# Three expert-row buffers instead of eight, roundings and weight splits moved to GpSimd, and a head sum cut in two

## The chip, the cores and the metric

The kernel runs on one core of one Trainium2 chip. The metric is the device time of the whole program in microseconds (us), shown as the median of the runs. PE is TensorE (PEld its weight load), DVE is VectorE, ACT is ScalarE, POOL is GpSimd and SP is SyncE, which here issues most of the DMAs.

## The reference, cut to what matters

Two decoder layers over 32 sequences of 56 tokens of width 128 (1,792 tokens), with a context of 1,500 rows for each sequence. The change touches the last two stages of the second layer, cross attention with 16 heads of 8 channels, and a mixture of 8 experts of width 512 with a capacity of 560 tokens each, beside a shared expert:

```python
# L1_xattn: H = 16 heads, D_K = 8, keys and values from the context
scores = jnp.einsum('bhqd,bhkd->bhqk', q, k) / jnp.sqrt(jnp.float32(D_K))
attn = jax.nn.softmax(scores, axis=-1)
ctx = jnp.einsum('bhqk,bhkd->bhqd', attn, v)
# L1_ffn: top-2 of E = 8 experts, capacity 560
expert_in = jnp.einsum('nec,nh->ech', dispatch, x)
hmid = jax.nn.silu(jnp.einsum('ech,ehf->ecf', expert_in, w1) + b1[:, None, :])
expert_out = jnp.einsum('ecf,efh->ech', hmid, w2) + b2[:, None, :]
y = jnp.einsum('nec,ech->nh', combine, expert_out)
shared = jax.nn.silu(x @ sw1 + sb1) @ sw2 + sb2
out = y + SHARED_SCALE * shared
```

## The kernel before

Stages follow one another: `begin`, retention and context attention, `experts0`, `causal_attention`, `head_attention`, `experts1`. Each engine has its own program; semaphores order them.

`head_attention` is pipelined over the 32 sequences, one item each, in three phases (keys, maxima, sums). For each item PE does 21 matmuls that find the largest score of each row (`peak`, L1751; m counts them), 48 score matmuls (`score`, L1770), 96 weighing matmuls of attention with values (`weigh`, L1761), 12 value projections (`values`, L1781) and one `sum_weights` (L1737). `weigh` has a column of ones beside the eight channels of each head, so row 9i+8 of a 32-row group holds the sum of the weights of head i of three; the fourth head of the group is in a second half, in rows 0 to 8. `sum_weights` multiplies both halves, 112 columns, by one matrix `spread_sum`, which spreads the sums over the rows. ACT turns them into reciprocals (`invert`, L1872 and L1874), and DVE multiplies (`divide`, L1989). On DVE, `divide` and `pick` (L1978 to L1983) stand between the maxima m=3 and m=4 (L2006).

`experts1` first routes the tokens: 28 indirect DMAs from POOL (L2245) write token rows into `slot_rows` in HBM, ordered by expert. When all have landed SP loads the rows of all eight experts into eight buffers `rows0` to `rows7` (L2203). An expert e (0 to 7) is then done on PE in this order:

```python
up_part(e, 0); down_part(e - 1, 2); up_part(e, 1); turn(e + 1); down_part(e - 1, 3)
up_part(e, 2); down_part(e, 0); up_part(e, 3); turn_out(e - 1); down_part(e, 1)
```

Each part is six matmuls of 128x280 (`three`, L2138 to L2140, twice). A value is cut into a rounded high part and the remainder, and three products stand for one. `turn(e)` transposes the rows of expert e (L2303), `turn_out` its result (L2313). ACT applies silu (L2431, `made`), then rounds it (`round_up`, L2422, `high_act`); DVE makes the remainder (L2491, `low`). DVE keeps the result (`keep_sums` L2497, `keep_out` L2503, `out_kept`), and POOL sends it by five indirect DMAs an expert (`send`, L2251, `out_sent`) to `token_rows` in HBM. The slot's token number, by which it is sent, is a column of the same `rows` buffer. POOL's program in this part is nothing but the eight `send`s.

Weights come in nine sets (0 is the shared expert's) through three raw buffers. `split` (POOL) or `cast` (ACT, L2398) with `rest` (DVE, L2466) cuts each set into high and low; there are six places for the result. Sets 0 to 2 are cut by POOL, 3 to 5 by ACT and DVE during the shared expert, 6 to 8 by ACT and DVE during experts 1 to 3 and 2 to 4. When all is sent, SP loads the rows back by token (L2211), PE joins the two experts of each token (L2368), and the output is stored.

Of the kernel before, what the change touches and what calls it, by code (L numbers as in the profile page):

```python
# [7 lines left out]
F32 = mybir.dt.float32  # L8
F32R = mybir.dt.float32r
ALU = mybir.AluOpType  # L10
# [13 lines left out]
E, F = 8, 512  # L24
# [12 lines left out]
def constants():  # L37
# [35 lines left out]
    out["spread_sum"] = ((p[:, None] // 32 == p[None] // 32) & (nine[:, None] == 9 * of[None] + 8)) * 1.0  # L73
    out["minus_ident"] = -np.eye(128)
# [1562 lines left out]
def head_attention(g):  # L1637
# [13 lines left out]
    with ExitStack() as ctx:  # L1651
# [37 lines left out]
        with nc.Block() as block:  # L1689
# [32 lines left out]
            def _(pe):  # L1722
# [236 lines left out]
            def _(dve):  # L1959
# [7 lines left out]
                v.memset(g.bank(PV), 1.0).then_inc(cleared, 1)  # L1967
# [175 lines left out]
def experts1(g):  # L2143
# [9 lines left out]
    with ExitStack() as ctx:  # L2153
# [7 lines left out]
        rows = [sb(f"rows{e}", [PART, 5, XW]) for e in range(E)]  # L2161
# [14 lines left out]
        rows_in = [sem(f"rows_in{e}") for e in range(E)]  # L2176
        turned, e_high, e_low, up, made, high_act, low, down, biased_out, turned_out, out_kept, lots_made = (
            sem(n) for n in ("turned", "e_high", "e_low", "up", "made", "high_act", "low", "down", "biased_out",
# [6 lines left out]
        f128 = lambda f: slice(f * 128, f * 128 + 128)  # L2185

# [3 lines left out]
        with nc.Block() as block:  # L2190
            @block.sync
            def _(sp):
                for s in range(N):
                    if s >= RAWS:
                        sp.wait_ge(w_low[s - RAWS], 2)
                    sp.dma_start(raw[s % RAWS][:, 0, :], g.d["Mw1"][s]).then_inc(raw_in[s % RAWS], 16)
                    sp.dma_start(raw[s % RAWS][:, 1, :].rearrange("p (f d) -> p f d", d=D), g.d["Mw2"][s].rearrange("(f p) d -> p f d", p=128)).then_inc(raw_in[s % RAWS], 16)
                    if s == 0:
                        sp.dma_start(b1[:], g.d["Mb1"].rearrange("e p f -> p e f")).then_inc(biases_in, 16)
                    if s == SETS - 1:  # L2200
                        sp.wait_ge(sent_all, 16 * 2 * TT)
                        for e in range(E):
                            sp.dma_start(rows[e][:], g.slot_rows[e * CAPACITY:(e + 1) * CAPACITY].rearrange("(n p) c -> p n c", p=PART)).then_inc(rows_in[e], 16)  # L2203
                for e in range(E):
                    sp.wait_ge(out_sent[e], 16 * 5)
                for i, (a, b) in enumerate(GROUPS):
                    if i >= 2:
                        sp.wait_ge(joined, i - 1)
                    for k in range(2):
                        source = g.token_rows[k * NT + a * 128:k * NT + b * 128].rearrange("(t p) d -> p t d", p=128)  # L2210
                        sp.dma_start(back[i % 2][:, k, 0:b - a, :], source).then_inc(back_in[i % 2], 16)  # L2211
                for i, (a, b) in enumerate(GROUPS):
                    sp.wait_ge(added, i + 1)
                    sp.dma_start(g.out[:, a * 128:b * 128], g.xt[:, a * 128:b * 128]).then_inc(stored, 16)
                sp.wait_ge(stored, 16 * len(GROUPS))

            @block.gpsimd
            def _(pool):
                def split(s):
                    pool.wait_ge(raw_in[s % RAWS], 32 * (s // RAWS + 1))  # L2220
                    for k in range(2):
                        pool.sem_inc(rounding, 1)
# [25 lines left out]
                def send(e):  # L2248
                    pool.wait_ge(out_kept, e + 1)
                    for n in range(5):  # L2250
                        nc.gpsimd.indirect_dma_start(out=g.token_rows, out_offset=bass.IndirectOffsetOnAxis(ap=rows[e][:, n, D:D + 1].bitcast(mybir.dt.int32), axis=0),  # L2251
                                                     in_=ow[e % 2][:, n, :], in_offset=None, bounds_check=2 * NT - 1, oob_is_err=False).then_inc(out_sent[e], 16)

                for e in range(E):
                    send(e)

            @block.tensor
            def _(pe):
# [37 lines left out]
                def turn(e):  # L2296
                    pe.wait_ge(rows_in[e], 16)
# [4 lines left out]
                    for n in range(5):  # L2302
                        mm = nc.tensor.transpose(g.ps[:, 2:4, :].rearrange("p a b -> p (a b)")[:, n * PART if n < 4 else 512:(n * PART if n < 4 else 512) + PART],  # L2303
                                                 rows[e][:, n, 0:D], c_["ident"][0:PART, 0:PART])
# [26 lines left out]
                def down_part(e, f):  # L2331
# [3 lines left out]
                    pe.wait_ge(high_act, n + 1)  # L2335
# [37 lines left out]
            def _(act):  # L2373
# [19 lines left out]
                def cast(s):  # L2393
                    act.wait_ge(raw_in[s % RAWS], 32 * (s // RAWS + 1))
                    if s >= SETS:
                        act.wait_ge(down, FT * (s - SETS)) if s > SETS else act.wait_ge(down0, UN)
                    for k in range(2):
                        nc.scalar.copy(wh[s % SETS][:, k, :], raw[s % RAWS][:, k, :]).then_inc(w_high[s], 1)  # L2398
# [19 lines left out]
                def round_up(n):  # L2418
                    act.wait_ge(made, n + 1)
                    if n >= FT:  # L2420
                        act.wait_ge(down, n + 1 - FT)
                    nc.scalar.copy(ring(hh, n), ring(hf, n)).then_inc(high_act, 1)  # L2422

                keep_high(0)
                for e in range(E):
                    for f in range(FT):
# [10 lines left out]
                        if f == 3 and 1 <= e <= 3:  # L2437
                            cast(SETS + e - 1)
# [3 lines left out]
            def _(dve):  # L2442
# [20 lines left out]
                def rest(s):  # L2463
                    for k in range(2):
                        dve.wait_ge(w_high[s], k + 1)
                        v.tensor_tensor(wl[s % SETS][:, k, :], raw[s % RAWS][:, k, :], wh[s % SETS][:, k, :].bitcast(F32), ALU.subtract).then_inc(w_low[s], 1)  # L2466
# [20 lines left out]
                def remainder(n):  # L2487
                    dve.wait_ge(high_act, n + 1)
# [17 lines left out]
                for e in range(E):  # L2506
# [11 lines left out]
                    if 2 <= e <= 4:  # L2518
                        rest(SETS + e - 2)
# [104 lines left out]
```

## Time and profile before

| | us |
|---|---|
| median of 3 runs (lowest, highest) | 1608.42 (1605.55, 1613.86) |
| time of the profiled execution | 1613.86 |
| its span | 1611.9 |
| PE busy, share of the span | 1453.4, 90% |
| DVE busy | 1037.6, 64% |
| ACT busy | 827.6, 51% |
| POOL busy | 672.4, 42% |

The profiled execution lies 5.4 us above the median, and its time 2.0 us above its span. The shares are averages over stages of different kinds. In the head attention (about 680 to 1420 us) PE hardly rests; in the experts (1497 to 1583 us) it has short gaps; at the end of the program it waits for transfers.

### The profile page before, as it was taken

The page shows a single profiled execution, that of the slowest core. Times are in us where ns is not written, and L with a number is a line of the kernel's source. Part 1 is how long each engine was busy: PE and PEld are TensorE (multiplying, and loading weights), DVE is VectorE, ACT ScalarE, POOL GpSimd, SP SyncE. Part 2 cuts the span into 40 slices and gives each one's busy share as a digit, 9 for nine tenths or more (in the row PEclk, how much of TensorE's full clock was granted, in tenths as well). Part 3 has the DMA queues.
Part 4 walks back from the last instruction along what each step waited for, and adds up shares of the span by engine and source line. Part 5 has one row for each costly group of instructions (what it writes and reads, how often), then busy time and mean ns, then how long its engine had stood idle before and what let it go on. Part 6 is the DMA issues. An engine that isn't in the chain of part 4 may idle for free. (4 is left out here: it accounts for less than half of the span.)

```text
span 1611.9 us, 43113 instructions
## 1 busy us (share of the span) xinstructions
PE 1453.4 (90%) x16061; PEld 1116.6 (69%) x16061; DVE 1037.6 (64%) x1692; ACT 827.6 (51%) x1297; POOL 672.4 (42%) x732
## 2 busy tenths in 40 slices
PE   7988899989999987679999999999999999985684
PEld 4445676679999656357777777777777777764583
DVE  4334545668788559467777777777777777535362
ACT  5553333432222337436666666666666666654461
POOL 2300000477787546444433444334443344147263
PEclk9879999999999999789999999999999999987797
DMA  2064984131110320285556655666556655331402
GB/s 78 23 173 136 241 240 131 40 110 63 65 42 23 55 51 2 61 199 116 129 141 153 136 129 127 143 153 134 129 127 143 153 133 129 83 80 38 110 25 85
DMA packets 72884, 174.36 MB, mean 108 GB/s; under 512 B 14989, under 2 KB 44286, under 8 KB 72800
## 3 DMA queue, kind: packets, MB, share of 16 engines
q1 hardware_dynamic: 67936, 157.72, 40.1%
q10 hardware_dynamic: 2688, 11.78, 2.5%
q0 software_dynamic: 2176, 3.71, 0.7%
q8 instruction: 57, 0.93, 0.2%
q14 instruction: 27, 0.22, 0.0%
HBM read 87.58 MB, written 9.56 MB: 60 GB/s over the span
## 5 line engine op out<-in xcount | busy, mean ns | idle before, releaser
L2006 DVE TENSOR_REDUCE hat_tops<-banks 128x1 f32<-128x500 f32 x672 | 439.3, 676 | 153.1 <-PE banks L1751 153.0
L1879 ACT ACTIVATE hat_pb<-banks 125x896 f32<-125x896 f32 x384 | 340.3, 916 | 226.5 <-PE banks L1770 222.7
L1751 PE MATMUL banks<-hat_kh,hat_qm 128*128 128x500 f32 x672 | 298.1, 462 | 5.7 <-DVE hat_tops L2006 3.5
L1770 PEld LDWEIGHTS banks<-hat_q,hat_k 128*125 128x125 f32 x1536 | 219.8, 189 | 74.8 <-issue 32.4
L1770 PE MATMUL banks<-hat_q,hat_k 128*125 128x224 f32 x1536 | 250.8, 286 | 16.2 <-ACT hat_pb L1879 9.2
L1948 POOL CAST hat_kh<-hat_kf 128x500 fp32r<-128x500 f32 x96 | 58.5, 609 | 404.3 <-ACT hat_kf L1892 388.3
L1761 PE MATMUL banks<-hat_pb,hat_vs 125*27 125x168 f32 (+1 forms) x6144 | 166.9, 261 | 0.1
L1761 PEld LDWEIGHTS banks<-hat_pb,hat_vs 125*27 125x27 f32 (+1 forms) x6144 | 132.2, 98 | 43.9 <-issue 24.4
L1751 PEld LDWEIGHTS banks<-hat_kh,hat_qm 128*128 128x128 f32 x672 | 127.8, 192 | 47.4 <-DVE hat_tops L2006 32.8
L1315 ACT ACTIVATE ffn_rg<-banks 128x448 f32<-128x448 f32 x128 | 69.9, 546 | 166.2 <-PE banks L1248 166.0
L1954 POOL TENSOR_TENSOR hat_kl<-hat_kf,hat_kh 128x500 fp32r<-128x500 f32 x96 | 118.2, 1258 | 2.1 <-DMA hat_k<-hat_kh 2.1
L1219 POOL CAST ffn_hh<-ffn_hf 128x448 fp32r<-128x448 f32 x112 | 91.5, 817 | 52.7 <-DVE ffn_hf L1365 51.8
L1365 DVE TENSOR_TENSOR ffn_hf<-ffn_rg,banks 128x448 f32<-128x448 f32 x128 | 79.0, 617 | 47.5 <-ACT ffn_rg L1315 45.8
L1781 PEld LDWEIGHTS banks<-w_HWvT,hat_ct 128*125 128x125 f32 x768 | 99.5, 189 | 4.6 <-ACT hat_vs L1886 0.5
L1015 POOL CAST ffn_wh<-ffn_raw 128x512 fp32r<-128x512 f32 x24 | 15.0, 627 | 209.0 <-DMA ffn_raw<-FWdT 209.0
L1791 PE MATMUL banks<-hat_ct,w_HWkT 128*128 128x500 f32 x192 | 98.4, 594 | 3.7 <-ACT hat_kf L1892 3.7
L1246 PE MATMUL banks<-n_xh,ffn_wh 128*128 128x448 f32 x256 | 95.8, 374 | 5.6 <-DVE ffn_hf L1365 4.2
L1781 PE MATMUL banks<-w_HWvT,hat_ct 128*125 128x128 f32 x768 | 100.5, 274 | 0.2 <-ACT hat_vs L1886 0.2
L1332 DVE TENSOR_TENSOR ffn_hl<-ffn_hf,ffn_hh 128x448 fp32r<-128x448 f32 x113 | 91.9, 814 | 4.1 <-POOL ffn_hh L1219 4.1
L1248 PE MATMUL banks<-n_xl,ffn_wh 128*128 128x448 f32 x256 | 94.5, 369 | 0.0
L1247 PE MATMUL banks<-n_xh,ffn_wl 128*128 128x448 f32 x256 | 94.4, 369 | 0.0
L1892 ACT ACTIVATE hat_kf<-banks,w_Hbk 128x500 f32<-128x500 f32 x96 | 65.1, 678 | 20.7 <-PE banks L1791 19.1
(338 smaller groups left out, 2721.8 us busy)
## 6 DMA issues: line engine op xcount, KB each, us to landing
hat_k<-hat_kh SPq DMA_DIRECT2D x256, 187.5 KB, 4.8
hat_ct<-ctxT SPq DMA_DIRECT2D x32, 750.0 KB, 6.1
hat_k<-hat_kl SPq DMA_DIRECT2D x128, 187.5 KB, 4.5
ctx_cx<-ctx SPq DMA_DIRECT2D x32, 672.0 KB
ctx_cd<-ctxT ACTq DMA_DIRECT2D x15, 750.0 KB, 5.0
ffn_cb<-expert_weights SPq DMA_DIRECT2D x8, 896.0 KB, 4.4
moe_raw<-Mw SPq DMA_DIRECT2D x18, 256.0 KB, 4.0
ctx_cx<-ctx SPq DMA_DIRECT2D x32, 78.0 KB
```

Of the source, the lines that this page charges most:

```text
L1246: nc.tensor.matmul(out, a_high, b_high, start=start, stop=False, skip_group_check=True)
L1247: nc.tensor.matmul(out, a_low, b_high, start=False, stop=False, skip_group_check=True)
L1248: return nc.tensor.matmul(out, a_high, b_low, start=False, stop=stop, skip_group_check=True)
L1332: low.inc(v.tensor_tensor(hl[:, j % 4, :], hf[:, j % 4, :], hh[:, j % 4, :].bitcast(F32), ALU.subtract))
L1751: peak_out.inc(nc.tensor.matmul(g.bank(PK + m % 2)[:, 0:SB], qm[u][:].rearrange("p h i -> p (h i)")[:, r * 128:r * 128 + 128], kh[u][:, c ...
L1761: mm = nc.tensor.matmul(g.bank(PV)[32 * j:32 * j + V9 * w, n * L:(n + w) * L], vs[u][:, t, HG * j + n:HG * j + n + w, :].rearrange("p h e ...
L1770: mm = nc.tensor.matmul(g.bank(2 * (t % 2) + j // 2)[0:SW, (j % 2) * QW:(j % 2 + 1) * QW], k3[u][:, j, t * SW:(t + 1) * SW], q3[u][:, j, : ...
L1781: mm = nc.tensor.matmul(g.bank(MISC)[0:SW, (i % 4) * D:(i % 4 + 1) * D], ct[u][:, i * SW:(i + 1) * SW], g.w["HWvT"][:], start=True, stop=True)
L1791: k_out.inc(nc.tensor.matmul(g.bank(MISC)[:, 0:SB], g.w["HWkT"][:], ct[u][:, n * SB:(n + 1) * SB], start=True, stop=True))
L1879: exped.inc(nc.scalar.activation(pb[t % 6][:].rearrange("p (n i) -> p n i", n=2), g.ps[0:SW, 2 * (t % 2):2 * (t % 2) + 2, 0:2 * QW], ACT.E ...
L1954: k_low.inc(nc.gpsimd.tensor_tensor(kl[:, cols], kf[:, cols], kh[u][:, cols].bitcast(F32), ALU.subtract))
L2006: peaked.inc(v.tensor_reduce(tops[:, r, n:n + 1], g.bank(PK + m % 2)[:, 0:SB], AX_X, ALU.max))
```

## The change

Four things are changed.

1. `sum_weights` becomes two matmuls of 56 columns, with a matrix each. The new matrix `spread_sum4` adds 128 columns to the constants; one clearing of a bank writes 0 instead of 1.
2. The eight `rows` buffers become three. SP loads experts 0 to 2 as before, and expert e from 3 on only when `out_sent[e - 3]` is complete.
3. The first of the four roundings of each expert (`n % FT == 0`) goes from ACT to POOL, and POOL does it ahead of a `send`: `send(e - 2)` now stands behind the rounding that belongs to expert e.
4. The cutting of weight sets 6, 7 and 8 goes from ACT and DVE to POOL, at experts 0, 2 and 3.

```diff
-                    sum_out.inc(nc.tensor.matmul(g.bank(MISC)[:, 0:2 * L], c_["spread_sum"], on[:].rearrange("p n i -> p (n i)"), start=True, stop=True))
+                    nc.tensor.matmul(g.bank(MISC)[:, 0:L], c_["spread_sum"], on[:, 0, :], start=True, stop=True)
+                    sum_out.inc(nc.tensor.matmul(g.bank(MISC)[:, L:2 * L], c_["spread_sum4"], on[:, 1, :], start=True, stop=True))
...
-                v.memset(g.bank(PV), 1.0).then_inc(cleared, 1)
+                v.memset(g.bank(PV), 0.0).then_inc(cleared, 1)
...
-        rows = [sb(f"rows{e}", [PART, 5, XW]) for e in range(E)]
+        rows = [sb(f"rows{u}", [PART, 5, XW]) for u in range(3)]
...
+        def high_of(n):
+            return (high_pool, n // FT + 1) if n % FT == 0 else (high_act, n - n // FT)
...
-                        for e in range(E):
+                        for e in range(3):
                             sp.dma_start(rows[e][:], g.slot_rows[e * CAPACITY:(e + 1) * CAPACITY].rearrange("(n p) c -> p n c", p=PART)).then_inc(rows_in[e], 16)
-                for e in range(E):
+                for e in range(3, E):
+                    sp.wait_ge(out_sent[e - 3], 16 * 5)
+                    sp.dma_start(rows[e % 3][:], g.slot_rows[e * CAPACITY:(e + 1) * CAPACITY].rearrange("(n p) c -> p n c", p=PART)).then_inc(rows_in[e % 3], 16)
+                for e in range(E - 3, E):
                     sp.wait_ge(out_sent[e], 16 * 5)
...
                     for k in range(2):
+                        if k == 0 and s >= SETS:
+                            pool.wait_ge(down, FT * (s - SETS)) if s > SETS else pool.wait_ge(down0, UN)
                         pool.sem_inc(rounding, 1)
...
                 for e in range(E):
-                    send(e)
+                    j = FT * e
+                    pool.wait_ge(made, j + 1)
+                    if e >= 1:
+                        pool.wait_ge(down, j + 1 - FT)
+                    pool.sem_inc(rounding, 1)
+                    nc.gpsimd.tensor_copy(ring(hh, j), ring(hf, j)).then_inc(high_pool, 1)
+                    if e >= 2:
+                        send(e - 2)
+                    if e in (0, 2, 3):
+                        split((6, None, 7, 8)[e])
+                send(E - 2)
+                send(E - 1)
...
-                    pe.wait_ge(rows_in[e], 16)
+                    pe.wait_ge(rows_in[e % 3], 16 * (e // 3 + 1))
...
                 def round_up(n):
-                    act.wait_ge(made, n + 1)
-                    if n >= FT:
-                        act.wait_ge(down, n + 1 - FT)
-                    nc.scalar.copy(ring(hh, n), ring(hf, n)).then_inc(high_act, 1)
+                    if n % FT:
+                        act.wait_ge(made, n + 1)
+                        if n >= FT:
+                            act.wait_ge(down, n + 1 - FT)
+                        nc.scalar.copy(ring(hh, n), ring(hf, n)).then_inc(high_act, 1)
...
-                        if f == 3 and 1 <= e <= 3:
-                            cast(SETS + e - 1)
...
-                    if 2 <= e <= 4:
-                        rest(SETS + e - 2)
```

## Rows read from the trace of the kernel before

**Rows 1.** The chain of work that ended last, around 1500 us: start, duration, what.
```profile
1497.70 3.43 DMA moe_rows<-slot_rows
1501.18 1.21 PE banks L2303 x5
```

**Rows 2.** Busy time by stretch: one head item, the slow stretches, experts 2 to 6.
```profile
1001.43:1023.85 22.42, 22.00 (x296) 17.36 (x295) 17.02 (x27) 14.69 (x20) 9.22 (x12) 1.00 0.59 137
...
1504.20:1510.30 6.10, 6.01 (x26) 5.86 (x27) 1.46 (x3) 3.06 (x6) 0.00 (x0) 0.50 1.19 275
...
1537.70:1541.00 3.30, 3.30 (x16) 3.25 (x15) 2.10 (x4) 1.28 (x2) 2.38 (x4) 0.50 0.17 50
...
1522.50:1569.70 47.20, 41.00 (x291) 38.31 (x290) 32.87 (x50) 30.63 (x55) 32.18 (x25) 0.96 0.09 26
```

**Rows 3.** Timeline of PE in one head item: start, duration, idle before.
```profile
1001.20 0.39 PE L1751 MATMUL banks<-hat_kh,hat_qm 128*128 128x500 f32 x1
1001.43 0.37 PE L1737 MATMUL banks<-hat_on,constants 128*128 128x112 f32 x2
1001.57 0.48 PE L1751 MATMUL banks<-hat_kh,hat_qm 128*128 128x500 f32 x1
...
1004.64 1.03 PE L1781 MATMUL banks<-w_HWvT,hat_ct 128*125 128x128 f32 x8
1005.75 0.50 PE L1751 MATMUL banks<-hat_kh,hat_qm 128*128 128x500 f32 x1
```

**Rows 4.** Timeline of PEld and DVE in that item.
```profile
1005.75 0.19 PEld L1751 LDWEIGHTS banks<-hat_kh,hat_qm 128*128 128x128 f32 x1 [0.26 <-DVE hat_tops L2006]
...
1002.95 1.42 DVE L1989 TENSOR_TENSOR wide<-hat_on,hat_rc 128x112 f32 x1
```

**Rows 5.** Timeline of PE in the experts.
```profile
1522.00 0.29 PE L2138 MATMUL banks<-moe_eh,moe_wh 128*128 128x280 f32 x1
...
1524.33 0.64 PE L2303 MATMUL banks<-constants,moe_rows 112*128 112x112 f32 x5
...
1536.49 0.37 PE L2138 MATMUL banks<-moe_hh,moe_wh 128*128 128x280 f32 x1 [2.26 <-DVE moe_hl L2491]
...
1562.66 0.64 PE L2303 MATMUL banks<-constants,moe_rows 112*128 112x112 f32 x5
...
1569.05 0.29 PE L2138 MATMUL banks<-moe_eh,moe_wh 128*128 128x280 f32 x1
```

**Rows 6.** Timeline of ACT: the silu of expert 2, part 0.
```profile
1522.71 0.73 ACT L2431 ACTIVATE moe_hf<-banks,moe_b 128x560 f32<-128x560 f32 x1
```

**Rows 7.** Timeline of POOL and SP: sends, and SP's first load behind them.
```profile
1533.35 4.46 POOL L2251 DMA_INDIRECT token_rows<-moe_ow,moe_rows  x1 [1.39 <-issue]
...
1545.02 1.87 POOL L2251 DMA_INDIRECT token_rows<-moe_ow,moe_rows  x1 [2.18 <-DVE moe_ow L2503]
...
1579.82 0.94 POOL L2251 DMA_INDIRECT token_rows<-moe_ow,moe_rows  x1 [2.77 <-DVE moe_ow L2503]
...
1591.02 0.94 POOL L2251 DMA_INDIRECT token_rows<-moe_ow,moe_rows  x1 [0.30 <-issue]
...
1593.15 11.27 SPq L2211 DMA_DIRECT2D moe_back<-token_rows  x8
```

**Rows 8.** Groups by line and shape, last 200 us: count, busy, mean ns, idle before.
```profile
L2422 ACT CAST moe_hh<-moe_hf 128x560 fp32r<-128x560 f32 x32 | 20.7, 651 | 0.0
L2466 DVE TENSOR_TENSOR moe_wl<-moe_raw,moe_wh 128x512 fp32r<-128x512 f32 x12 | 7.7, 684 | 0.0
L2225 POOL TENSOR_TENSOR moe_wl<-moe_raw,moe_wh 128x512 fp32r<-128x512 f32 x6 | 7.6, 1268 | 0.5
L2223 POOL CAST moe_wh<-moe_raw 128x512 fp32r<-128x512 f32 x6 | 3.7, 610 | 42.4 <-DMA moe_raw<-Mw 42.4
```

**Rows 9.** One line's instructions, POOL casts of experts0: min/median/max ns.
```profile
L1219 POOL CAST ffn_hh<-ffn_hf x112: 553/767/969, 340.7 to 547.5; 128x448 fp32r<-128x448 f32 x112
```

**Rows 10.** One line's instructions: the loads of the expert rows.
```profile
DMA to landing us min/median/max: 3.4/5.7/7.0
```

More of the change, by code:

```diff
@@ L73, in constants @@
     out["spread_sum"] = ((p[:, None] // 32 == p[None] // 32) & (nine[:, None] == 9 * of[None] + 8)) * 1.0
+    out["spread_sum4"] = ((p[:, None] // 32 == p[None] // 32) & (nine[:, None] == 8)) * 1.0
     out["minus_ident"] = -np.eye(128)
@@ L2175, in experts1 @@
         up0, made0, high0, low0_pool, low0_dve, down0, mixed0 = (sem(n) for n in ("up0", "made0", "high0", "low0_pool", "low0_dve", "down0", "mixed0"))
-        rows_in = [sem(f"rows_in{e}") for e in range(E)]
-        turned, e_high, e_low, up, made, high_act, low, down, biased_out, turned_out, out_kept, lots_made = (
-            sem(n) for n in ("turned", "e_high", "e_low", "up", "made", "high_act", "low", "down", "biased_out",
+        rows_in = [sem(f"rows_in{u}") for u in range(3)]
+        turned, e_high, e_low, up, made, high_pool, high_act, low, down, biased_out, turned_out, out_kept, lots_made = (
+            sem(n) for n in ("turned", "e_high", "e_low", "up", "made", "high_pool", "high_act", "low", "down", "biased_out",
                              "turned_out", "out_kept", "lots_made"))
@@ L2250, in send @@
                     for n in range(5):
-                        nc.gpsimd.indirect_dma_start(out=g.token_rows, out_offset=bass.IndirectOffsetOnAxis(ap=rows[e][:, n, D:D + 1].bitcast(mybir.dt.int32), axis=0),
+                        nc.gpsimd.indirect_dma_start(out=g.token_rows, out_offset=bass.IndirectOffsetOnAxis(ap=rows[e % 3][:, n, D:D + 1].bitcast(mybir.dt.int32), axis=0),
                                                      in_=ow[e % 2][:, n, :], in_offset=None, bounds_check=2 * NT - 1, oob_is_err=False).then_inc(out_sent[e], 16)
                 for e in range(E):
-                    send(e)
+                    j = FT * e
[10 more added lines that the diff above has]
+                send(E - 1)
             @block.tensor
@@ L2303, in turn @@
                         mm = nc.tensor.transpose(g.ps[:, 2:4, :].rearrange("p a b -> p (a b)")[:, n * PART if n < 4 else 512:(n * PART if n < 4 else 512) + PART],
-                                                 rows[e][:, n, 0:D], c_["ident"][0:PART, 0:PART])
+                                                 rows[e % 3][:, n, 0:D], c_["ident"][0:PART, 0:PART])
                     mm.then_inc(turned, 1)
@@ L2394, in cast @@
                     act.wait_ge(raw_in[s % RAWS], 32 * (s // RAWS + 1))
-                    if s >= SETS:
-                        act.wait_ge(down, FT * (s - SETS)) if s > SETS else act.wait_ge(down0, UN)
                     for k in range(2):
-                        nc.scalar.copy(wh[s % SETS][:, k, :], raw[s % RAWS][:, k, :]).then_inc(w_high[s], 1)
+                        nc.scalar.copy(wh[s][:, k, :], raw[s % RAWS][:, k, :]).then_inc(w_high[s], 1)
                 for j in range(UN):
```

7 lines of the change are left out of this document (4 added, 3 removed).

## The prediction

> **What bounds the kernel now.** I read three views for each of the two stages that the change touches, first the busy time by stretch, then the timelines of the engines, then the chain of waits, and looked in each for what is late when an engine stands still. In the head attention one item takes 22.42 us, and PE is busy for 22.00 of them, DVE for 17.0, ACT for 14.7 and POOL for 9.2 [rows 2]. So it goes by PE, and what is added to PE there counts 32 times unless a wait swallows it. In experts 2 to 6 (1522.5 to 1569.7 us) PE is busy for 41.0 of 47.2 us, at a granted clock of 0.96, with DVE and ACT far below it and POOL at 32 us [rows 2]. Again PE sets the pace; its 6.2 us of idle time are short waits for DVE, the longest 2.26 us [rows 5]. That is all that lighter work on ACT and DVE can bring. POOL is no idle engine here: its sends come 1.24 us apart (from 1579.82 to 1591.02 there are nine steps, 11.20 us) [rows 7], so five take 6.2 us of an expert's 9.4 (47.2 over five). What matters most is a thing that no view shows as a wait: before, the rows of all eight experts are loaded ahead, and `turn` of a later expert finds its rows there. The transposes of `turn(3)` start at 1524.33, right behind the part ahead of them, with no idle time noted, and so do those at 1562.66 [rows 5].
>
> **The head sum in two.** One matmul record pair (L1737) becomes two, each with its own 128x128 weight load; the columns stay 112 in all. What PE then does more is two records. Lower bound: nothing, since the columns are the same. Upper bound: the eight records of L1781, also 128 columns of moving data with a weight load each, take 1.03 us, 0.13 us a record [rows 3], so 0.26 us an item and 8.3 us for 32 items. Between two peaks the pair now takes 0.37 us, from 1001.20 to 1001.57, of which the peak itself has most [rows 3]. I expect nearly all of it to be swallowed. Four microseconds later PE stands for 0.26 us until DVE has finished a maximum (1005.75) [rows 4]. DVE is late there because `divide`, held by 1.42 us of its own at 1002.95, stands between two maxima [rows 4], and neither its start nor its length hangs on 0.2 us of PE work. The wait recurs in the next item at 22.4 us distance. If it did not cover the pair, the full 8.3 us would show. I take 1 us, near the covered end, and keep 0 and 8.3. The larger constants ride in a load at the start that ends before its users, and clearing to 0 costs what clearing to 1 costs: nothing.
>
> **Roundings and splits to POOL.** ACT loses eight casts of 0.65 us, one an expert, and six weight casts; DVE loses six subtractions of 0.68 us [rows 8]. POOL gains eight casts and six pairs of 0.61 and 1.27 us [rows 8], about 17 us. None of ACT's or DVE's relief is on PE's path beyond the 6.2 us. The rounding itself comes sooner than before, since ACT did it only behind the silu of the next part, and `down_part(e, 0)`, which needs it, is four parts later. `split` stands behind the send in experts 2 and 3, 3.8 us each, while POOL's next duty is a whole expert away. By themselves these two edits are worth 0 to -6 us.
>
> **Three row buffers.** This is where the time goes. SP may load the rows of expert e (3 to 7) only when `out_sent[e - 3]` is full. POOL issues that send in its turn e-1, behind the rounding of part 0 of expert e-1. That rounding waits for the silu of `up_part(e-1, 0)`. But PE wants the rows two parts after `up_part(e-1, 0)`. So between a silu's start and `turn(e)` there is now a chain, and `turn(e)` is in order on PE, with everything else queued behind it: `down_part(e-2, 3)`, for which DVE's `keep_sums` and `keep_low` wait in turn, then the rest of the expert. For expert 3, from the silu's start at 1522.71 [rows 6]:
>
> silu 0.73 [rows 6]; POOL's cast 0.77, the middle of 112 casts of 128x448, with 0.61 [rows 8] and 0.97 [rows 9] as bounds for 128x560, which no row shows; the first send 1.87+0.30, as at 1545.02, where DVE works beside it, with 0.94+0.30 as the lower bound and that as the upper, because DVE soon runs dry behind the stopped PE [rows 7]; three more steps of 1.24, 3.7; from the last send's start to SP's next load 2.13 (1591.02 to 1593.15) [rows 7]; the load 3.43 [rows 1], the shortest of eight, taken because it is alone, where the median of the eight queued together is 5.7 [rows 10]; hand-overs 0.1. The sum is 13.0, with 11.9 and 15.5 as bounds. `turn(3)` would start at 1535.7 instead of 1524.3: a stall of 11.4 us.
>
> GPSIMD Engine Reference of the Trainium skill, section Key points, says that GpSimd shares its SBUF interfaces with VectorE and contends with instructions that have two SBUF inputs. The trace agrees where DVE subtracts beside a send (1.87 us, once 4.46, against 0.94) [rows 7].
>
> The stall repeats for experts 3 to 7, five times, and nothing carries over: each chain begins at a silu that comes only after the last `turn`. What follows `turn` until the next expert's first silu took 7.1 us (1562.66 to about 1569.7) [rows 5]. It will take longer, because the granted clock falls when PE rests. After 24 us without work PE ran from 1501.2 to 1510.3 at 0.50 (1.2 GHz), and a gap of 2.26 us alone was followed by 3.3 us at 0.50, from 1537.7 to 1541.0 [rows 1, 2, 5]. So a stall of 11 us will surely be followed by work at 1.2 GHz, for between 3.3 and 9.1 us; I take 5, since PE has steady work from the start, unlike at 1501, where it paused again. Half of that is lost: 2.5 us (1.6 to 4.5).
>
> One expert: 13.0 + 7.1 + 2.5 = 22.6 us; five of them 113, where the five took 47. That is +66 us. The bounds: 11.9 + 7.1 + 1.6 = 20.6, +56; 15.5 + 7.1 + 4.5 = 27.1, +89.
>
> **What does not change.** At the end, `send(6)` waits for `out_kept` as before (1579.82 [rows 7]); `send(5)`, now late by some 5 us, has finished by then. From there the chain is the same.
>
> **Sum.** 66 + 1 - 0 = 67 us. Against the profiled execution's own time that is 1613.9 + 67 = 1681; that execution lay 5.4 us above the median of the runs shown, so I give 1608.4 + 67, rounded to 1676.
>
> **Rivals.** (a) The clock stays low for the whole stretch after each `turn`. PE's work in it, 26 records in 6.10 us at the lower level [rows 2], is 0.23 us a record against 0.13 at the full one, so 5 us more for the 7.1: 25.1 an expert, +79 and 1688. For it: the 9.1 us at 1501. Against it: the return after 3.3 us at 1541. TensorE: Matmul & The Clock Gate of the Trainium skill, section Loop structure matters more than you think, describes this: a long DMA wait ahead of every burst makes each burst run cold. (b) The reload is slower than alone, 5.7 us [rows 10], or POOL starved by DVE: five times 2.3 more, 1687. (c) The chain is shorter, all parts at their lower bounds: +56 and no head cost, 1664 down to 1658 if the sum gains the whole 6 us. (d) Faster: POOL finishes the send before PE asks, and the casts taken off ACT and DVE free PE's 6.2 us [rows 2]: 1602. It needs a chain of no more than about 3 us from silu to rows, where five sends alone take 6.2. I see no way, and leave it for a misreading of the order. (e) The change does not do what it says, as the reload finds its buffer free by an earlier release: no stall, 1608 to 1610.
>
> **Chances.** Likeliest 0.70, with its own range of 1664 to 1688; (a) 0.10; (b) 0.07; (c) 0.09; (d) 0.02; (e) 0.02. From 1656 to 1694 about 0.85 is held, and the rest lies outside on both sides. A measurement of this kernel can tell about 0.5%, 8 us: faster 0.02, same 0.02, slower 0.96.
>
> **What would show it.** In the changed kernel's trace: five idle times of about 11 us ahead of L2303, put down to the DMA of `moe_rows`; SP waiting for `token_rows` five times; the clock at 0.5 behind each; `sum_weights` of four records with the item still near 22.4 us; the last 25 us as before. I am wrong if `turn` waits less than 8 us, or if an item of the head attention grows by over 0.1 us.

## The result, and the profile after

| | before | changed |
|---|---|---|
| median of 4 runs each (lowest, highest), us | 1611.14 (1605.55, 1614.54) | 1677.56 (1669.63, 1683.95) |
| profiled execution, its span, us | 1613.86, 1611.9 | 1673.79, 1672.0 |

The changed kernel takes 1.0413 times as long, with a 95% interval of 1.0355 to 1.0472: slower by 66 us. The profiled executions differ by 59.9 us. Every execution starts its later stages some us earlier or later than the next, so I read differences inside a stage from the profiles and whole differences from the medians. In the changed kernel the transposes are L2324, the silu is L2452, POOL's rounding is L2270, a send L2261, the cuts of the weights L2233 and L2235, the reload L2211, and the three matmuls of a part L2140 to L2142.

The transposes of the rows of experts 3 to 7, one line's instructions (the first 22 of 25): durations, then what PE sat idle for ahead of them (us, times).

```profile
L2324 PE MATMUL banks<-constants,moe_rows x22: 394/394/448, 1539.5 to 1623.0; 112*128 112x112 f32 x22
...
  DMA moe_rows<-slot_rows: 56.6, 5
```

The chain of work that ended last in the changed kernel, through expert 2's silu and the turn of expert 3 (start, duration, what), as [rows 1] was for the first expert:

```profile
1524.75 0.74 ACT moe_hf L2452
...
1528.68 1.45 POOL token_rows L2261
...
1530.43 0.94 POOL token_rows L2261
...
1532.93 0.94 POOL token_rows L2261
...
1534.18 2.24 DMA token_rows<-moe_ow,moe_rows
...
1536.44 3.02 DMA moe_rows<-slot_rows
...
1539.50 1.19 PE banks L2324 x5
```

This is the predicted chain, link for link: silu, rounding and sends on POOL, completion of the last send, SP's load, and only then the transposes that stood at 1524.33 with no idle time in [rows 5]. PE stands still five times ahead of L2324, 56.6 us in all, 11.3 us a time.

The busy time by stretch, the columns of [rows 2]: experts 2, 3 and 6, each from its first silu to the next expert's; 2 us inside a stretch behind a `turn`; 1.5 us some three us later; the head item of [rows 2].

```profile
1524.75:1547.16 22.41, 9.44 (x59) 8.81 (x60) 7.25 (x10) 5.24 (x9) 11.77 (x10) 0.70 0.10 27
1547.16:1569.70 22.54, 9.79 (x58) 9.34 (x58) 6.86 (x10) 5.24 (x9) 11.57 (x10) 0.70 0.09 24
1590.07:1610.57 20.50, 9.93 (x58) 9.51 (x58) 5.24 (x9) 5.24 (x10) 5.68 (x6) 0.75 0.10 26
1582.00:1584.00 2.00, 2.00 (x10) 2.00 (x11) 0.00 (x0) 0.69 (x2) 0.00 (x0) 0.50 0.00 0
1587.00:1588.50 1.50, 1.50 (x15) 1.50 (x14) 0.74 (x1) 0.72 (x2) 0.00 (x0) 1.00 0.00 0
1001.43:1023.85 22.42, 22.06 (x300) 17.62 (x299) 17.08 (x27) 14.70 (x21) 9.21 (x11) 1.00 0.59 137
```

In an expert PE now works for under 10 of 20 to 22 us, where it had 41.0 of 47.2 us over five experts [rows 2]. The head item still takes 22.42 us.

Silu starts of part 0, read from ACT's timeline, place the loss:

| expert | 0 | 1 | 2 | 3 | 4 | 5 | 6 | 7 | last silu |
|---|---|---|---|---|---|---|---|---|---|
| before | 1506.1 | 1513.9 | 1522.7 | 1532.7 | 1543.7 | 1552.2 | 1560.9 | 1569.8 | 1576.2 |
| changed | 1508.3 | 1516.6 | 1524.8 | 1547.2 | 1569.7 | 1590.1 | 1610.6 | 1631.0 | 1637.0 |

From expert 2's silu to expert 7's it was 47.1 us and is 106.2: +59.1 us, nearly all of the 60 by which the profiled executions differ. The stages ahead give +2 and what follows expert 7's silu is shorter by about 1.

### The profile page after: what moved, and what is told of

It is laid out like the page before. It is cut to its first block and busy times, and to the rows that moved or that the text cites. A ratio compares the mean times of both kernels' runs of the same rounds, so it can differ in the third digit from the quotient of the medians.

```text
span 1672.0 us, 43242 instructions
## 1 busy us (share of the span) xinstructions
PE 1462.6 (87%) x16125; PEld 1130.5 (68%) x16125; DVE 1039.0 (62%) x1686; ACT 820.5 (49%) x1283; POOL 687.5 (41%) x752
## 5 line engine op out<-in xcount | busy, mean ns | idle before, releaser
L2324 PE MATMUL banks<-constants,moe_rows 112*128 112x112 f32 x40 | 8.9, 385 | 81.8 <-DMA moe_rows<-slot_rows 81.8
```

## The experiments

A shorthand for all of them: the *expert stage* is the time from the first silu to the last, in the profile of the kernel concerned. It was 70.2 us before and is 128.8 us in the changed kernel. Ratios are to the kernel before, with their 95% intervals; its median was 1603 to 1608 us beside these runs. Each stage length is read from one execution.

### Is it the buffers?

**e2_only_rows3**: the kernel before with three buffers and nothing else; POOL's order of sends stays as it was.

```diff
-        rows = [sb(f"rows{e}", [PART, 5, XW]) for e in range(E)]
+        rows = [sb(f"rows{u}", [PART, 5, XW]) for u in range(3)]
...
+                for e in range(3, E):
+                    sp.wait_ge(out_sent[e - 3], 16 * 5)
+                    sp.dma_start(rows[e % 3][:], g.slot_rows[e * CAPACITY:(e + 1) * CAPACITY].rearrange("(n p) c -> p n c", p=PART)).then_inc(rows_in[e % 3], 16)
...
```

> The kernel before with three row buffers as the only edit: roundings and splits stay on ACT and DVE, POOL sends as soon as a result is kept. Buffer theory: the chain now begins at the kept result instead of the silu; from a turn to the kept result 7.7 us, then five sends, landing, reload 10.6 us, so 18.3 us an expert plus some 2 us of low clock, against 9.4: about +54 us (45 to 60), close to the whole change. Rival (POOL's work and order): within 10 us of the kernel before.

Measured: 1663.56 us (1657.03 to 1665.28), ratio 1.0355 [1.0279, 1.0431]. Experts 2 to 6 take 106.1 us, from 1515.70 to 1621.81, against 106.2 in the changed kernel. That the sums agree to 0.1 us is in part chance, as single experts lie up to 1 us apart (21.4, 23.4, 20.7, 20.9 and 19.8 us against 22.4, 22.5, 20.4, 20.5 and 20.4). The three buffers alone make the stall. No rounding stands ahead of a send here; the first send of an expert waits for the kept result:

```profile
1538.41 4.47 POOL L2254 DMA_INDIRECT token_rows<-moe_ow,moe_rows  x1 [13.74 <-DVE moe_ow L2506]
```

So the silu and the rounding at the head of the chain are the form that it has in the changed kernel. The loss of this size is there without them, from the reload's wait for the send alone.

**e1_rows8, e4_rows5, e3_rows4**: the changed kernel with eight, five and four buffers; a reload waits for the send of the expert that had the buffer before.

```diff
-        rows = [sb(f"rows{u}", [PART, 5, XW]) for u in range(3)]
+        rows = [sb(f"rows{u}", [PART, 5, XW]) for u in range(8)]
...
```

> The changed kernel with eight row buffers again; the head sum, the roundings and splits on POOL and the order of the sends stay changed. Buffer theory (a reload that waits for a send is what costs): no transpose waits for rows after the first expert, the five-expert stretch is back at 45 to 48 us, and the time is that of the kernel before, -6 to +2 us. Rival (POOL's new work and the place of the sends behind the roundings cost): at least 30 us of the 66 remain. Lighter ACT and DVE could show as up to 6 us less than before.

> The changed kernel with five row buffers. Buffer theory: the send starts two experts earlier, 20 us ahead of the need of a chain of 12 to 15, so no wait for rows is left and the time equals that of eight buffers within 2 us. Rival: within 10 us of the changed kernel.

> The changed kernel with four row buffers. Buffer theory: the send that frees a buffer now starts one expert (9.4 us) earlier. The chain from a silu to the rows was 12.2 to 14.7 us in the changed kernel, and PE comes to the transposes 11.0 us after that silu, so four waits of 1 to 4 us are left: +4 to +14 us against the kernel before, more than 50 us less than the changed kernel. Rival: within 10 us of the changed kernel.

| buffers | 3 (changed) | 4 | 5 | 8 |
|---|---|---|---|---|
| median, us | 1677.6 | 1627.4 | 1617.3 | 1622.1 |
| ratio | 1.0413 | 1.0149 | 1.0079 | 1.0111 |
| 95% interval | 1.0355 to 1.0472 | 1.0075 to 1.0222 | 1.0047 to 1.0110 | 1.0033 to 1.0189 |
| expert stage, us | 128.8 | 78.9 | 78.0 | 77.8 |

One buffer more takes away most of the loss: the expert stage is 1 us longer than with eight buffers, 5 us by the medians. But the waits for rows are not all gone. With four buffers PE still stands ahead of three transposes, for 12.3 us together:

```profile
1539.67 1.20 PE L2324 MATMUL banks<-constants,moe_rows 112*128 112x112 f32 x5 [6.52 <-DMA moe_rows<-slot_rows]
...
1550.66 0.70 PE L2324 MATMUL banks<-constants,moe_rows 112*128 112x112 f32 x5 [1.64 <-DMA moe_rows<-slot_rows]
...
1563.49 1.20 PE L2324 MATMUL banks<-constants,moe_rows 112*128 112x112 f32 x5 [4.16 <-DMA moe_rows<-slot_rows]
```

The stage is still only 1 us longer, because with eight buffers PE stands in the same experts for another reason: 11.0 us of waits for DVE, of which the largest is shown below, where with four buffers such waits come to 0.9 us. I had expected four waits of 1 to 4 us and +4 to +14 us; it is +21 us (12 to 36). With five buffers no transpose behind the first expert's waits.

Eight buffers do not bring back the time of before: the expert stage stays 7.6 us longer, and the whole 16 us by the medians, where I had expected -6 to +2. A second cost is hidden under the stall.

**e9_ids**: the changed kernel with its three buffers. DVE copies the five token numbers of an expert to a table of their own once the rows are there; the sends read the table, and the reload waits for the transposes and this copy.

```diff
+        ids = sb("ids", [PART, E, 5], mybir.dt.int32)
...
-                    sp.wait_ge(out_sent[e - 3], 16 * 5)
+                    sp.wait_ge(turned, e - 2)
+                    sp.wait_ge(ids_kept, e - 2)
...
-                        nc.gpsimd.indirect_dma_start(out=g.token_rows, out_offset=bass.IndirectOffsetOnAxis(ap=rows[e % 3][:, n, D:D + 1].bitcast(mybir.dt.int32), axis=0),
+                        nc.gpsimd.indirect_dma_start(out=g.token_rows, out_offset=bass.IndirectOffsetOnAxis(ap=ids[:, e, n:n + 1], axis=0),
...
+                    v.tensor_copy(ids[:, e, :], rows[e % 3][:, :, D].bitcast(mybir.dt.int32)).then_inc(ids_kept, 1)
...
```

> The changed kernel, still with three row buffers, but the token numbers are copied out of each buffer by DVE into a small table of their own when the rows have been transposed, and SP reloads a buffer when it has been transposed and copied, not when its send has landed. Theory (what costs is that the reload waits for the send, not that there are three buffers): no wait for rows in experts 2 to 6, the time within 5 us of the changed kernel with eight buffers (1622). Rival (three buffers are too few for the reload itself): waits of several us remain, the time above 1640.

Measured: 1618.78 us (1612.25 to 1627.05), ratio 1.0069 [1.0038, 1.0100]; expert stage 75.7 us. SP's timeline and the transposes of experts 2 to 7 in that kernel:

```profile
1507.77 37.82 SPq L2214 DMA_DIRECT2D moe_rows<-slot_rows  x5
...
L2328 PE MATMUL banks<-constants,moe_rows x30: 257/258/261, 1519.2 to 1572.2; 112*128 112x112 f32 x30
```

All five reloads are issued between 1507.77 and 1545.59, the last some 27 us before the last transposes at 1572.2, and for these no idle time is noted. With the same three buffers the stall is gone, and 59 us with it. So the count of buffers was not the cause by itself. The cause is that the send of the result reads a column of the buffer: the transposes of expert e are made during expert e-1, its send during expert e+2, and the buffer is held all the while.

### What eight buffers leave: POOL's queue

**e8_rows8_nosplit**: e1_rows8 with the cutting of sets 6, 7 and 8 back on ACT and DVE; the roundings stay on POOL.

```diff
-                    if e in (0, 2, 3):
-                        split((6, None, 7, 8)[e])
...
+                        if f == 3 and 1 <= e <= 3:
+                            cast(SETS + e - 1)
...
+                    if 2 <= e <= 4:
+                        rest(SETS + e - 2)
```

> Eight row buffers and the changed kernel's roundings on POOL, but the cutting of weight sets 6 to 8 back on ACT and DVE. POOL-queue theory (in the run with eight buffers the splits of 3.8 us ahead of a rounding made POOL late, DVE waited 5.3 us for it and PE 4.9 us): that wait is gone or under 1.5 us, the first silu to the last is 70 to 72 us as before instead of 77.8, and the time is 6 to 8 us below the eight-buffer run. Rival (the rounding on POOL itself, behind a send of 6.2 us, is what is late): at least 5 us of the 7.7 remain.

Measured: 1612.79 us (1604.92 to 1617.75), ratio 1.0059 [1.0033, 1.0085]; expert stage 71.3 us against 77.8 with the cuts on POOL. The intervals of the two ratios overlap, so the difference rests on the profiles. The trace of e1_rows8 has a wait that fits it. POOL, DVE and PE from 1533.97 to 1545 (start, duration, idle before):

```profile
1533.97 0.94 POOL L2261 DMA_INDIRECT token_rows<-moe_ow,moe_rows  x1 [0.30 <-issue]
1535.22 3.70 POOL L2261 DMA_INDIRECT token_rows<-moe_ow,moe_rows  x1 [0.30 <-issue]
1538.91 0.62 POOL L2233 CAST moe_wh<-moe_raw 128x512 fp32r<-128x512 f32 x1
1539.62 1.27 POOL L2235 TENSOR_TENSOR moe_wl<-moe_raw,moe_wh 128x512 fp32r<-128x512 f32 x1
...
1541.52 1.26 POOL L2235 TENSOR_TENSOR moe_wl<-moe_raw,moe_wh 128x512 fp32r<-128x512 f32 x1
1542.73 0.65 POOL L2270 CAST moe_hh<-moe_hf 128x560 fp32r<-128x560 f32 x1
...
1535.43 2.01 DVE L2539 TENSOR_TENSOR wide<-constants,top_share 128x1792 f32<-128x1792 f32 x1
1537.37 0.73 DVE L2510 TENSOR_TENSOR moe_hl<-moe_hf,moe_hh 128x560 fp32r<-128x560 f32 x1
1543.41 0.74 DVE L2510 TENSOR_TENSOR moe_hl<-moe_hf,moe_hh 128x560 fp32r<-128x560 f32 x1 [5.31 <-POOL moe_hh L2270]
...
1544.92 0.40 PE L2140 MATMUL banks<-moe_hh,moe_wh 128*128 128x280 f32 x1 [4.90 <-DVE moe_ot L2516]
```

The rounding of expert 3 stands behind five sends and one cut. It comes at 1542.73, 3.8 us later for the cut alone. DVE waits 5.31 us for it, and with the remainder its `keep_sums` is late too, for which PE waits 4.90 us. The same place in e8_rows8_nosplit, without the cut:

```profile
1530.88 4.94 POOL L2261 DMA_INDIRECT token_rows<-moe_ow,moe_rows  x1 [0.30 <-issue]
...
1532.33 2.02 DVE L2543 TENSOR_TENSOR wide<-constants,top_share 128x1792 f32<-128x1792 f32 x1
1534.27 0.73 DVE L2512 TENSOR_TENSOR moe_hl<-moe_hf,moe_hh 128x560 fp32r<-128x560 f32 x1
1536.52 0.74 DVE L2512 TENSOR_TENSOR moe_hl<-moe_hf,moe_hh 128x560 fp32r<-128x560 f32 x1 [1.52 <-POOL moe_hh L2270]
...
1538.03 0.60 PE L2140 MATMUL banks<-moe_hh,moe_wh 128*128 128x280 f32 x1 [0.77 <-DVE moe_ot L2518]
```

The two waits are 1.52 and 0.77 us instead of 5.31 and 4.90. The whole expert becomes only 1.9 us shorter by it (13.7 against 15.6); the other 4.2 of the 6.5 us lie in experts 4 to 6, together 26.2 against 30.3.

In both kernels one send takes 3.7 to 4.9 us instead of 0.94, and the rounding stands behind it. DVE's lines show what it meets: the multiplication of 2.0 us over 1,792 columns (it makes the matrices `lots` by which PE later joins the experts) and the subtractions right behind it, all with two inputs in SBUF. Such a send is in ten of the fourteen profiles, [rows 7] among them, and in each it ends 0.8 us behind the last of this unbroken run of DVE (1535.82 behind 1535.00 here, 1538.92 behind 1538.10 in e1_rows8, 1537.81 behind 1537.00 in the kernel before). In the other four no send stands there, and the instruction that does is the long one: a cast in the changed kernel, e7_warm and e10_warm10 (2.6 to 2.9 us), a subtraction in e12_splits (2.96 instead of 1.26). No run takes the multiplication away, so this is shown by place and not by an edit.

**e12_splits**: the kernel before with the three cuts on POOL, two ahead of the first send and one behind it, and no rounding on POOL.

```diff
+                split(6)
+                split(7)
                 for e in range(E):
                     send(e)
+                    if e == 0:
+                        split(8)
...
-                        if f == 3 and 1 <= e <= 3:
-                            cast(SETS + e - 1)
...
-                    if 2 <= e <= 4:
-                        rest(SETS + e - 2)
```

> The kernel before with only the cutting of weight sets 6 to 8 moved to POOL, sets 6 and 7 ahead of the first send, where POOL stands idle, and set 8 behind the first send. No rounding waits behind POOL. Queue theory: POOL's extra 11.4 us lie where nobody waits, and ACT and DVE have less to do in experts 2 to 4; the stretch from the first silu to the last is 68 to 70.5 us (70.1 before), the time -3 to 0 us. Rival (DVE and POOL hinder each other wherever they meet): the stretch grows by over 2 us.

Measured: 1613.32 us (1607.12 to 1622.13), ratio 1.0039 [1.0010, 1.0068]; expert stage 76.3 us. I had expected no loss, and it lost 6 us in the profile and 6 by the medians. No rounding was behind the cuts here, so the queue of e1_rows8 is not the whole answer. 5.5 of the 6.1 us are in one expert (13.96 us where the same one took 8.51 before). There the trace of e12_splits shows DVE late without an engine to blame, and PE waiting for it:

```profile
1542.01 0.74 DVE L2495 TENSOR_TENSOR moe_hl<-moe_hf,moe_hh 128x560 fp32r<-128x560 f32 x1 [1.51 <-ACT moe_hh L2428]
1545.01 0.80 DVE L2501 TENSOR_SCALAR moe_ot<-banks,moe_b 128x560 f32<-128x560 f32 x1 [2.26 <-remote]
...
1545.87 0.60 PE L2138 MATMUL banks<-moe_hh,moe_wh 128*128 128x280 f32 x1 [3.44 <-DVE moe_ot L2501]
```

ACT stood in the same place for 4.34 us, until 1547.17, while POOL's sends went on every 1.25 us. What held DVE and ACT stays open.

Over all profiles the sorting is clear, though each expert stage is of one execution: 69.8 to 70.6 us in the four kernels that leave both kinds of work on ACT and DVE (before, e5_head_two, e6_head_five, e11_const), 71.3 us with the roundings on POOL (e8_rows8_nosplit), and 75.7 to 78.0 us in the four with the cuts on POOL and no stall at `turn` (e1_rows8, e4_rows5, e9_ids, e12_splits).

### The clock behind the stall

**e7_warm, e10_warm10**: the changed kernel with 22 or 10 needless matmuls on PE in each of the five waits, ahead of the transposes. They add work that changes no result.

```diff
+                    if 2 <= e < E - 1:
+                        pe.wait_ge(made, FT * e + 2)
+                        keep_warm(g, 4 + 2 * (FT * e % 2), 10)
                     if e + 1 < E:
                         turn(e + 1)
```

> The changed kernel with 22 matmuls that compute nothing needed put on PE during each of the five waits, behind the silu of part 1. Clock theory: the granted clock stays at 1.0 or returns before the rows land, the stretch from the transposes to the next silu falls from 8.2 to 6.5 or 7 us in experts 4 to 6, and the time falls by 5 to 9 us; the waits themselves stay. Rival (the stretch is set by DVE's chain of keep_sums and keep_low): it stays at 8 us and the time stays the same.

> The changed kernel with 10 needless matmuls instead of 22 in each of the five waits. Twenty records of 0.38 us are 7.6 us and end ahead of the rows' landing. Clock theory: the stretch from the transposes to the next silu falls from 8.2 to about 6.3 us in experts 4 to 6, a period from 20.4 to 18.5 us, the time by 5 to 9 us against the changed kernel (1677.6 in the median). Rival (DVE's chain sets the stretch): no change.

e7_warm: 1691.81 us (1687.13 to 1694.91), ratio 1.0559 [1.0518, 1.0601], slower than the changed kernel. PE's timeline in it, and then in e10_warm10, there with the stretch behind the transposes in the columns of [rows 2]:

```profile
1575.81 16.80 PE L191 MATMUL banks<-constants 128*128 128x448 f32 x44 [0.82 <-ACT moe_hf L2455]
1592.45 0.64 PE L2324 MATMUL banks<-constants,moe_rows 112*128 112x112 f32 x5
```

```profile
1563.98 1.20 PE L2324 MATMUL banks<-constants,moe_rows 112*128 112x112 f32 x5 [4.00 <-DMA moe_rows<-slot_rows]
...
1574.89 7.78 PE L191 MATMUL banks<-constants 128*128 128x448 f32 x20 [0.82 <-ACT moe_hf L2455]
1584.36 0.70 PE L2324 MATMUL banks<-constants,moe_rows 112*128 112x112 f32 x5 [1.69 <-DMA moe_rows<-slot_rows]
...
1584.36:1590.66 6.30, 6.13 (x46) 5.68 (x46) 3.04 (x6) 3.25 (x7) 0.00 (x0) 1.00 0.00 0
```

The 44 records of 22 matmuls take 16.80 us, 0.38 us each, which is longer than the wait they should fill: I had made the filler too long, and it became the bound. With 20 records they end 1.69 us before the rows land. e10_warm10: 1663.78 us (1660.29 to 1670.53), ratio 1.0363 [1.0323, 1.0403]. From 1584.36 to the next silu at 1590.66 it is 6.30 us, at a granted clock of 1.00; in the changed kernel the same stretch takes 8.15 to 8.24 us in the same place of experts 3 to 6. So the slower clock costs 1.9 us there. In experts 4 to 6 the filler brought 1.8 to 2.0 us (18.5 to 18.6 against 20.4 to 20.5). In experts 2 and 3 it brought nothing (22.57 and 22.45 us): there PE stood for 4.36 and 4.00 us more between the filler and the transposes, which then ran at 0.50. The profiles thus give 5.7 us in all, as I had expected; the ratios to the kernel before differ by 8 us.

### The head sum

**e5_head_two**: the kernel before with the sum in two, the new constants, and the clearing to 0. **e6_head_five**: the same with the first of the two matmuls done four times, ten records for two. **e11_const**: the kernel before with only the 128 constant columns, which nothing reads.

```diff
+                    for _ in range(4):
+                        nc.tensor.matmul(g.bank(MISC)[:, 0:L], c_["spread_sum"], on[:, 0, :], start=True, stop=True)
+                    sum_out.inc(nc.tensor.matmul(g.bank(MISC)[:, L:2 * L], c_["spread_sum4"], on[:, 1, :], start=True, stop=True))
...
```

> The kernel before with the head sum in two matmuls, its longer constants and the clearing to 0 as the only edits. Cover theory: an item stays within 0.05 us of 22.42, and what is lost is lost at the start of the program, where the longer constants land later and PE's clock is low: +2 to +4 us in all. Rival (the pair lies on PE's path): 0.2 to 0.26 us an item, +7 to +8 us over the 32 items.

> As the head sum in two, with its first matmul done four times over (the same values written again): ten records where the kernel before has two. Cover theory: the wait for DVE swallows about 0.25 us, then the pair shows; eight more records at 0.11 to 0.13 us are 0.9 to 1.0 us, so an item grows by 0.6 to 0.8 us, +20 to +26 us in all. Rival (the records go into slack all over the item): the item grows by less than 0.2 us.

> The kernel before with the 128 further columns of constants loaded and not used. If the larger load at the start costs what the profiles of the changed kernels show ahead of the head attention (some 2 us by 50 us of the run, 4 to 6 by 660 us), the time is 3 to 6 us above the kernel before; if those are differences between executions, it is the same within 3 us.

The sum's instructions (min/median/max ns, first and last start) in the kernel before, in e5_head_two and in e6_head_five:

```profile
L1737 PE MATMUL banks<-hat_on,constants x64: 257/273/363, 754.8 to 1420.4; 128*128 128x112 f32 x64
```

```profile
L1738 PE MATMUL banks<-hat_on,constants x64: 211/274/317, 761.2 to 1427.3; 128*128 128x56 f32 x64
```

```profile
L1739 PE MATMUL banks<-hat_on,constants x256: 211/275/317, 753.4 to 1440.0; 128*128 128x56 f32 x128
```

From the first sum to the last are 31 items: 665.6, 666.1 and 686.6 us. Two records more cost 0.5 us over all of them. Eight more cost 21.0, 0.68 us an item. At the 0.13 us a record of [rows 3] they are 1.03 us, so by that estimate some 0.35 us of it is swallowed. What swallows it can be read from the waits of PE's weight loads between 755 and 1420 us (us in total, times, longest), in the same three kernels:

```profile
PEld banks L1751 <- DVE hat_tops L2006: 24.0, 86, 0.8
```

```profile
PEld banks L1753 <- DVE hat_tops L2008: 17.1, 59, 0.9
```

```profile
PEld banks L1754 <- DVE hat_tops L2009: 16.8, 58, 0.9
```

The pair takes 6.9 us out of the predicted wait for DVE, about 0.22 us an item, and shows as 0.5 us in the time. With ten records the wait shrinks no further: the pair fits under it, ten records don't.

The whole kernels: e5_head_two 1609.82 us (1601.88 to 1621.87), ratio 1.0037 [1.0004, 1.0070]; e6_head_five 1632.39 (1630.60 to 1634.97), 1.0192 [1.0155, 1.0229]; e11_const 1612.59 (1604.20 to 1619.73), 1.0034 [1.0004, 1.0064]. I had expected +2 to +4 us for the first, and it is +7 (1 to 11). The constants alone measure nearly as much, +5 us (1 to 10). No stage of e11_const's profile shows them (its span is 1602.3 us, shorter than before). The 5 us are at the limit of what can be told, and where they would lie stays open.

## Why the prediction came out right, and where its steps did not

**The cause: right, and shown.** The predicted tie was that a reload waits for a send which itself waits, on POOL, for a silu two parts ahead of the `turn`. The chain of the changed kernel has these links in this order, five times. Three buffers alone reproduce the loss (e2_only_rows3, 106.1 us against 106.2), though without the silu and the rounding in the chain; cutting the tie between send and buffer, with three buffers kept, removes it (e9_ids). Nothing carried over from one expert to the next, as argued. The rivals of a slower reload and of an early release are out: the five reloads landed in 3.0 to 3.2 us, and each waited for its send. The other half of rival (b), POOL starved by DVE, did happen, in two of the five chains, as the next paragraph shows.

**The chain's length: right as a sum, wrong in its parts.** Forecast 13.0 us from silu to `turn`; measured 14.75, 14.39, 12.16, 12.32 and 12.16, 13.2 in the mean. The short ones beat the forecast because the first send took 1.27 + 0.30 and not 1.87 + 0.30 us, and the load 3.0 and not 3.43. The two long ones hold a link that I had mis-sized, the cast on POOL, put at 0.77 with 0.61 and 0.97 as bounds. POOL's and DVE's timelines of the changed kernel:

```profile
1525.67 2.85 POOL L2270 CAST moe_hh<-moe_hf 128x560 fp32r<-128x560 f32 x1 [7.51 <-ACT moe_hf L2452]
1548.09 2.64 POOL L2270 CAST moe_hh<-moe_hf 128x560 fp32r<-128x560 f32 x1 [9.11 <-PE banks L2142]
1570.62 0.65 POOL L2270 CAST moe_hh<-moe_hf 128x560 fp32r<-128x560 f32 x1 [9.43 <-ACT moe_hf L2452]
...
1525.34 2.01 DVE L2539 TENSOR_TENSOR wide<-constants,top_share 128x1792 f32<-128x1792 f32 x1
1527.28 0.73 DVE L2510 TENSOR_TENSOR moe_hl<-moe_hf,moe_hh 128x560 fp32r<-128x560 f32 x1
...
1547.55 2.02 DVE L2539 TENSOR_TENSOR wide<-constants,top_share 128x1792 f32<-128x1792 f32 x1
```

Both casts start while DVE multiplies two inputs over 1,792 columns (2.0 us), with a subtraction of two inputs right behind it, and both end 1.2 us after the multiplication and 0.5 us after the subtraction; without them the cast takes 0.65. So POOL got on little or not at all as long as these DVE instructions ran. I had read the bounds off 112 casts of another stage, where DVE does other work. GPSIMD Engine Reference of the Trainium skill, section Key points, names contention with VectorE instructions that have two SBUF inputs; this case agrees, with 2.85 us against 0.65. The prediction had this contention for the sends and left it out for the cast.

**The clock: right in kind, too large.** Behind the `turn` at 1581.86 the granted clock is 0.50, and 1.00 again from 1587.00, five us later, for which I had taken 5. Behind the first `turn`, at 1539.50, it was back after 3.0 us, under my lower bound of 3.3:

```profile
1540.70:1542.50 1.80, 1.80 (x9) 1.80 (x9) 0.34 (x1) 0.69 (x2) 0.00 (x0) 0.50 0.04 9
1542.50:1544.50 2.00, 2.00 (x16) 1.88 (x15) 1.21 (x4) 1.27 (x2) 0.00 (x0) 1.00 0.00 0
```

The stretch from `turn` to silu was put at 7.1 + 2.5 = 9.6 us and took 7.66 to 8.24, 8.1 in the mean. e10_warm10 tells the two terms apart: 6.3 us at full clock and 1.9 for the clock. The 7.1 had been read from a stretch that holds short waits for DVE; it has 0.9 us without PE work, where the 6.3 us of e10_warm10 have 0.2; behind a stall of 11 us DVE has little left to be late with. The rival of a clock low for the whole stretch is out. TensorE: Matmul & The Clock Gate of the Trainium skill, section Loop structure matters more than you think, has a burst behind a long DMA wait run cold; here the first five of the eight us behind the `turn` at 1581.86 did, and the rest ran at full clock.

So an expert takes 13.2 + 8.1 = 21.2 us instead of 22.6, and five give +59.1 and not +66. This term was the one that was too large, by 7 us.

**Roundings and splits: wrong in sign, hidden here.** The step said that "`split` stands behind the send in experts 2 and 3, 3.8 us each, while POOL's next duty is a whole expert away", and that the two edits are worth 0 to -6 us. In the kernels without a stall the cuts on POOL cost 4 to 7 us of the expert stage (75.7 to 78.0 against 71.3), and the roundings about 1 (71.3 against 70.2), which lies near the spread of the four kernels without them. A whole expert is 9 us, and five sends, a rounding and a cut are 6.2 + 0.7 + 3.8 = 10.7, and more when a send takes 3.7; I had summed POOL's extra work over the whole stage and not by expert. For e12_splits, which has no rounding there, the mechanism is open. In the changed kernel itself the cuts lie inside the stall (1535.12 to 1538.98, while PE waits until 1539.50), so this error did not reach the time. With five or eight buffers, or with the table of token numbers, it did: the two edits together cost 5.5 to 7.8 us of the expert stage where a gain was forecast.

**The head sum: right.** Forecast +1 us, measured +0.5, with the cover shown by the waits for DVE in e5_head_two and e6_head_five. **Constants:** put at 0; the medians of two kernels say some +5 (1 to 10 for the constants alone), of which no row tells the place.

**The end: right.** SP's last wait ends at 1653.94, 16.9 us behind the last silu at 1637.04; before it was 1593.15 behind 1576.24, also 16.9.

**The sum.** +59 for the buffers, +0.5 for the head sum and, by the medians, some +5 for the constants: 64 to 65, against 66.4 measured and 67 forecast. The forecast is this close because a term too large by 7 us stood beside one left out of about 5. The same ledger for the others: 5 + 0.5 + 7.6 = 13 for e1_rows8 (16 measured, interval 5 to 30), 5 + 0.5 + 5.5 = 11 for e9_ids (11 measured), 5 + 0.5 + 1.1 = 7 for e8_rows8_nosplit (10 measured), 5 + 0.5 + 7.8 = 13 for e4_rows5 (11 measured). It is worst for e3_rows4, 5 + 0.5 + 8.7 = 14 where 21 is measured (12 to 36). A sum that misses by up to 7 us elsewhere does not prove its 5 us here.

None of these versions beats the kernel before.

## What to carry to other kernels

A buffer is free when its last reader is done, and that may be a small side reader far behind the big one; before buffers are made fewer, follow each reader's completion back to the event that starts it, and if that chain is longer than the work it has to hide under, copy the side reader's few bytes elsewhere. Count a queue's work by the period in which it must be done, not over the stage: POOL had 10.7 us of duties in a period of 9. Add what another engine does beside it: here a DVE multiplication of 2.0 us held up what POOL was doing under it, a send in some of the kernels and a cast in others. An idle time that bounds the kernel also hides what else was made worse, so a part of a change that costs nothing here may cost when the large part is mended.

## What the runs showed of the hardware

- POOL's 128x560 cast, 0.65 us alone, took 2.85 and 2.64 us when it started under a 2.0 us DVE multiplication with two SBUF inputs and a subtraction behind it; it ended 0.5 us behind the subtraction both times.
- A lone reload of 112 partitions by five rows landed in 3.0 to 3.2 us, against 3.43 for the first of eight in a queue.
- Needless fp32 matmuls of 128x448 take 0.38 us a record; ten matmuls (20 records, 7.8 us) kept the clock up where PE then stood for 1.6 to 1.7 us, and won 1.8 to 2.0 us in each of three experts; where PE stood for 4.0 and 4.4 us behind them the clock was at 0.50 and they won nothing. 22 of them (16.8 us) outlasted the wait and made the program slower.
- In ten of fourteen profiles one indirect send of POOL takes 3.7 to 4.9 us instead of 0.94. It starts at most 1.5 us ahead of the same 2.0 us DVE multiplication and ends 0.8 us behind the last of the two-input DVE instructions that run on without a gap.
